# Last stage of a two-layer graph network: sums, bias and residual formed in PSUM by TensorE, layer norm read from PSUM

**Trace summary.** The page is one execution under the profiler, slowest core; times in us unless marked ns, Lnnn a source line. Parts: engine busy times, 40 slices in busy tenths (PEclk is TensorE's granted clock), DMA queues, the critical chain, the costliest instruction groups (busy, mean ns, idle before and its releaser), DMA issues.

```text
span 1860.0 us, 58342 instructions
## 1 busy us (share of the span) xinstructions
PE 978.7 (53%) x16034; PEld 856.1 (46%) x16034; DVE 1396.4 (75%) x3714; ACT 920.9 (50%) x2802; POOL 1224.1 (66%) x1225
## 2 busy tenths in 40 slices
PE   0447787777767699377651454544545299400000
PEld 0336666666656588255541454544545288300000
DVE  2458999989998799899951454555555399599998
ACT  0387676766666433277762323333233233566663
POOL 0777777777775288555547777777777477754442
PEclk9777888888898799665675666666666599755555
DMA  2234555545554333255543444444444343233332
GB/s 58 42 73 112 128 120 128 123 116 123 122 120 104 94 99 99 87 197 198 199 161 78 96 104 105 111 100 108 104 104 112 74 107 101 77 107 105 110 111 80
DMA packets 278212, 204.39 MB, mean 110 GB/s; under 512 B 94470, under 2 KB 246461, under 8 KB 278142
## 3 DMA queue, kind: packets, MB, share of 16 engines
q1 hardware_dynamic: 235774, 165.84, 31.2%
q0 software_dynamic: 25088, 25.74, 8.0%
q10 hardware_dynamic: 17280, 11.99, 2.5%
HBM read 125.32 MB, written 77.73 MB: 109 GB/s over the span
## 4 chain that ended last, share of the span: by engine, by line
POOL 32%; DVE 24%; issue 20%; ACT 5%; DMA 5%; DVEq 4%; PE 4%; POOLq 2%; SPq 2%; ACTq 1%
POOL work L546 20%; POOL acc L298 9%; DVE work L1084 4%; DVE work L1069 3%; DVE work L946 2%; DVEq L293 2%; DMA work<-in_x 2%; POOL work L505 2%; DVE work L1074 2%; DVE onehot L890 2%; DVE acc L1005 1%; DVE work L957 1%; DVE work L947 1%; DMA idx_now<-idx 1%; PE bank L1177 1%
## 5 line engine op out<-in xcount | busy, mean ns | idle before, releaser
L1136 PE MATMUL bank<-steprow,onehot 128*128 128x65 bf16 (+1 forms) x14208 | 586.3, 207 | 327.1 <-DVE onehot L890 274.4
L1136 PEld LDWEIGHTS bank<-steprow,onehot 128*128 128x128 bf16 x14208 | 555.0, 107 | 358.4 <-DVE acc L298 190.4
L505 POOL DMA_INDIRECT work<-in_x,idx_now x392 | 426.8, 1089 | 164.0 <-issue 113.1
L546 POOL DMA_INDIRECT work<-hs_dram,idx_now x392 | 380.6, 971 | 133.6 <-issue 119.1
L298 POOL TENSOR_TENSOR acc<-acc,work 128x260 f32 (+1 forms) x240 | 194.6, 811 | 115.0 <-ACT work L656 51.9
L718 ACT ACTIVATE work<-work,ewe 128x64 f32<-128x64 f32 x392 | 98.9, 335 | 309.7 <-DMA work<-hs_dram,idx_now 309.7
L918 DVE TENSOR_TENSOR work<-work 128x520 f32<-128x520 f32 x98 | 67.6, 690 | 237.5 <-ACT work L598 237.3
L911 DVE TENSOR_SCALAR onehot<-node_of,rel 128x512 bf16<-128x512 bf16 x480 | 233.5, 563 | 12.9 <-PE bank L1136 12.7
L890 DVE TENSOR_SCALAR onehot<-node_of,rel 128x512 bf16<-128x512 bf16 x704 | 234.9, 375 | 0.0
L298 DVE TENSOR_TENSOR acc<-acc,bank 128x260 f32 (+1 forms) x352 | 147.6, 419 | 59.3 <-issue 50.2
L656 ACT ACTIVATE work<-bank 128x260 f32<-128x260 f32 (+1 forms) x240 | 91.0, 386 | 165.6 <-PE bank L1136 104.7
(11 more groups left out here) (183 smaller groups left out, 1781.5 us busy)
## 6 DMA issues: line engine op xcount, KB each, us to landing
steprow<-rows_dram SPq DMA_DIRECT2D x472, 97.5 KB
rows_dram<-work SPq DMA_DIRECT2D x98, 390.0 KB, 3.7
x_dram<-work SPq DMA_DIRECT2D x49, 256.0 KB, 2.0
hs_dram<-work SPq DMA_DIRECT2D x49, 256.0 KB, 2.2
work<-x_dram SPq DMA_DIRECT2D x49, 256.0 KB, 2.7
work<-in_ef SPq DMA_DIRECT2D x97, 128.0 KB
work<-in_x SPq DMA_DIRECT2D x48, 256.0 KB, 2.8
out<-work SPq DMA_DIRECT2D x48, 256.0 KB, 2.2
```

Source lines behind the costliest of these rows:

```text
L505: nc.gpsimd.indirect_dma_start(g1[u][:, o:o + D], None, x[:, :], bass.IndirectOffsetOnAxis(ap=idx_now[u][:, n:n + 1], axis=0)).then_inc(s_ ...
L546: nc.gpsimd.indirect_dma_start(g3[u][:, n * D:(n + 1) * D], None, hs_d[:, :], bass.IndirectOffsetOnAxis(ap=idx_now[u][:, n:n + 1], axis=0) ...
L1136: last = T.matmul(u[:, q, 0:cols], onehot[:, n, t, q * P:(q + 1) * P], steprow[:, 4 * v + n, t, part, 0:cols], start=(t == 0 and part == 0 ...
```

**Old kernel.**

- time, median of 3 runs: 1857.93 us (1852.25 to 1860.38)
- the profiled execution: its own time, and its span: 1861.82 us, 1860.0 us
- last stage: first ScalarE scaling to the end of the span: 1612.7 to 1860.0 us
- busy from 1660 to 1820 us: DVE, ACT, POOL, PE: 151.7, 99.7, 76.1, 0 of 160 us
- granted TensorE clock from 1640 us on (1 is 2.4 GHz): 0.50
- wait of VectorE between a batch's last statistic and their aggregate: 0.16 us

**Task.**

```python
# N = E = 50000, D = 64
edge_index = stack([src, dst])
x = layernorm(x + L0(x, edge_attr_64, src, dst, W0, b0))          # first layer
# second layer, L1:
norm = dinv[src] * ew * dinv[dst]                                  # with self loops
out  = segment_sum((x @ W1.T)[src] * norm[:, None], dst) + bias
out  = where(out > 0, out, prelu_w * out)
x = layernorm(x + out)                                             # the last stage ends here
```

**Modification.** TensorE now multiplies the scaled sums of a batch by the identity into one of four PSUM banks, and adds the bias there as a second product: three bf16 parts of the bias row, prepared ahead of the stage, against a matrix of ones. ScalarE reads the negative part from PSUM. GpSimd forms `(1 - slope) * negative part + x1` in two instructions, and a third TensorE product by the identity adds it to the bank. VectorE reads the statistics from PSUM, and normalises with two instructions over 512 columns, a subtraction that reads PSUM and a multiplication in SBUF. The lags of the stages change too: VectorE's normalisation from 7 to 4, ScalarE's inverse deviation from 6 to 4 and its negative part from 2 to 1.

```diff
-            staged(sp, (8, store_out, 4), (0, load_x1, 4))
+            staged(sp, (7, store_out, 4), (0, load_x1, 4))
 ...
-            def add_bias(b, u, i):
-                pool.wait_ge(S["o_sc"], b + 1)
-                nc.gpsimd.tensor_tensor(nodes(b), nodes(b), b1r[:, :].unsqueeze(1).broadcast_to([P, 8, D]), ALU.add).then_inc(S["o_b"], 1)
-
-            def add_x1(b, u, i):
-                pool.wait_ge(S["o_y"], b + 1)
+            def with_x1(b, u, i):
+
+                pool.wait_ge(S["o_neg"], b + 1)
+                pool.wait_ge(s_x1in[u], 16 * (i + 1))
+                if not first(b):
+                    pool.wait_ge(S["o_z"], b - 1)
                 held(pool)
-                nc.gpsimd.tensor_tensor(nodes(b), nodes(b), xdt[u].rearrange("p (n f) -> p n f", f=D), ALU.add).then_inc(S["o_z"], 1)
-
-            staged(pool, (4, add_x1, 2), (1, add_bias, 2))
+                nc.gpsimd.tensor_scalar(xdt[u % 2], xds[u % 2], omslo, None, ALU.mult).then_inc(S["o_t"], 1)
+                pool.wait_ge(S["o_t"], b + 1)
+                nc.gpsimd.tensor_tensor(xdt[u % 2], xdt[u % 2], xin[u], ALU.add).then_inc(S["o_y"], 1)
+            staged(pool, (1, with_x1, 4))
 ...
             def negative_part(b, u, i):
 
-                act.wait_ge(S["o_b"], b + 1)
+                act.wait_ge(S["o_v"], b + 1)
                 if not first(b):
                     act.wait_ge(S["o_y"], b - 1)
-                held(act)
-                nc.scalar.activation(xds[u].rearrange("p (n f) -> p n f", f=D), accn[:, bass.ds(8 * b, 8), 0:D], ACT.Relu, scale=-1.0).then_inc(S["o_neg"], 1)
+                nc.scalar.activation(xds[u % 2], v_p[u][:, :], ACT.Relu, scale=-1.0).then_inc(S["o_neg"], 1)
 ...
-            staged(act, (6, inverse_deviation, 2), (2, negative_part, 2), (0, scale_sum, 2))
+            staged(act, (4, inverse_deviation, 2), (1, negative_part, 4), (0, scale_sum, 2))
 ...
+            V.memset(ones3, 1.0)
+            V.memset(bsel, 0.0)
+            link(V.tensor_copy(brest, b1r[:, :]))
+            for part in range(3):
+                link(V.tensor_copy(bparts, brest))
+                V.scalar_tensor_tensor(bsel, bparts, ident[:, part:part + 1], bsel, ALU.mult, ALU.add)
+                link(V.tensor_tensor(brest, brest, bparts, ALU.subtract))
+            V.tensor_copy(bias3.rearrange("p (n f) -> p n f", f=D), bsel[0:3, :].unsqueeze(1).broadcast_to([3, BATCH, D]))
 ...
-            def with_x1(b, u, i):
-
-                dve.wait_ge(S["o_neg"], b + 1)
-                dve.wait_ge(s_x1in[u], 16 * (i + 1))
-                if not first(b):
-                    dve.wait_ge(S["o_z"], b - 1)
-                V.scalar_tensor_tensor(xdt[u % 2], xds[u % 2], omslo, xin[u], ALU.mult, ALU.add).then_inc(S["o_y"], 1)
-
             def statistics(b, u, i):
 
                 dve.wait_ge(S["o_z"], b + 1)
-                if not first(b):
-                    dve.wait_ge(S["o_out"], b - 1)
+                held(dve)
                 for n in range(BATCH):
-                    last = V.bn_stats(stats[u][:, n, :], at(accn, BATCH * b + n)[:, :, 0:D].rearrange("p n f -> p (n f)"))
+                    last = V.bn_stats(stats[u % 2][:, n, :], v_p[u][:, n * D:(n + 1) * D])
 ...
-                for n in range(BATCH):
-                    last = V.tensor_scalar(x1s[u][:, n * D:(n + 1) * D], at(accn, BATCH * b + n)[:, :, 0:D].rearrange("p n f -> p (n f)"),
-                                           mv[u % 2][:, n, 0:1], inv[u % 2][:, n:n + 1], ALU.subtract, ALU.mult)
-                last.then_inc(S["o_out"], 1)
-
-            staged(dve, (7, normalise, 4), (3, with_x1, 4), (5, statistics, 2))
+                y = x1s[u].rearrange("p (n f) -> p n f", f=D)
+                V.tensor_tensor(y, v_p[u][:, :].rearrange("p (n f) -> p n f", f=D),
+                                mv[u % 2][:, :, 0].unsqueeze(2).broadcast_to([P, BATCH, D]), ALU.subtract).then_inc(S["o_cen"], 1)
+                dve.wait_ge(S["o_cen"], b + 1)
+                V.tensor_tensor(y, y, inv[u % 2].unsqueeze(2).broadcast_to([P, BATCH, D]), ALU.mult).then_inc(S["o_out"], 1)
+
+            staged(dve, (3, statistics, 4), (4, normalise, 4))
 ...
+            def values(b, u, i):
+                pe.wait_ge(S["o_sc"], b + 1)
+                if not first(b, 4):
+                    pe.wait_ge(S["o_cen"], b - 3)
+                held(pe)
+                v = v_p[u][:, :].rearrange("p (n f) -> p n f", f=D)
+                T.matmul(v, ident, accn[:, bass.ds(8 * b, 8), 0:D], start=True, stop=False, skip_group_check=True)
+                T.matmul(v_p[u][:, :], ones3, bias3, start=False, stop=True, skip_group_check=True).then_inc(S["o_v"], 1)
+
+            def residual(b, u, i):
+                pe.wait_ge(S["o_y"], b + 1)
+                T.matmul(v_p[u][:, :], ident, xdt[u % 2], start=False, stop=True, skip_group_check=True).then_inc(S["o_z"], 1)
+            staged(pe, (2, residual, 4), (0, values, 4))
```

More of the change, by code:

```diff
@@ L214, in gnn_kernel @@
         epst, omslo = cb.take(1), cb.take(1)
+        ones3 = cb.take(P // 2, 3).bitcast(BF16)
+        bias3 = cb.take(4 * D, 3).bitcast(BF16)
+        bparts = cb.take(D // 2).bitcast(BF16)
+        brest = cb.take(D)
+        bsel = cb.take(D)
         rows3_w = [cb.take(8 * R) for _ in range(2)]
@@ L225, in gnn_kernel @@
         h_p = bank[2:4]
+        v_p = bank[0:4]
         names = """passed pads nat_d nat_s nat_w flags_d misc_d consts_d weights_d dch src_ready ppe0 ppe1 ppe2 cst16 sources
@@ L230, in gnn_kernel @@
         rc_ready q_ready w_ready captured fix_row fix_pe fix_q fix_a fix_store deg_max dinv_sqrt z1 z z_sum z_cen z_sq
-        z_sum2 z_var z_std z_rstd x1_t x1_tc hsp hs_out hs_acc x1m p3_clear o_sc o_b o_neg o_y o_z o_st o_mv o_ln o_inv o_out""".split()
+        z_sum2 z_var z_std z_rstd x1_t x1_tc hsp hs_out hs_acc x1m p3_clear o_sc o_v o_neg o_t o_y o_z o_st o_mv o_ln o_inv o_cen o_out""".split()
         S = {n: sem("s_" + n) for n in names}
@@ L1073, in statistics @@
                 for n in range(BATCH):
-                    last = V.bn_aggr(mv[u][:, n, :], stats[u][:, n, :])
+                    last = V.bn_aggr(mv[u % 2][:, n, :], stats[u % 2][:, n, :])
                 last.then_inc(S["o_mv"], 1)
@@ L1226, in _ @@
             late_sets(ph[1])
+            pe.wait_ge(S["p3_clear"], 1)
+            def values(b, u, i):
[10 more added lines that the diff above has]
+            staged(pe, (2, residual, 4), (0, values, 4))
 def kernel(x, src, dst, edge_attr_64, edge_weight, L0_gnn_W, L0_gnn_b, L1_gnn_W, L1_gnn_bias, L1_gnn_prelu_w):
```

**Effect.** Slower: a run takes 0.69% more time than it did.

The changed kernel takes 1868.98 us (median; 1866.44 to 1874.36), against 1857.93 us before: the ratio is 1.0069, with a 95% interval of 1.0042 to 1.0095. It is slower, where faster was forecast. The profiled execution took a span of 1872.4 us (before 1860.0 us).

A forecast was written before the change was run, and what follows sets the result against it. The prediction took VectorE to set the old 4.85 us turn and a ScalarE-TensorE loop the new one, at 4.4 us. 49 turns times (4.4 - 4.85) gives -22 us, plus some 2 for bias parts: 1838 us, range 1818 to 1876.

The forecast's parts named there:

- What bounded the kernel: Last stage before the change: VectorE alone sets the turn, repeating every 4.85 us with next to no gap.
- The new loop: Last stage: ScalarE's negative part and scaling and TensorE's values wait on each other; 4.2 us at full clock, 5.3 at half.
- the handovers: Three handovers in the loop between ScalarE and TensorE, some 0.15 us each.
- the loop's shadow: Last stage: residual product, GpSimd's two operations and inverse deviation fit beside the loop between ScalarE and TensorE.
- The clock: TensorE's clock in the last stage: a mixture of full and half, mostly full, giving 4.4 us a turn.
- The other side that it named: Last stage at half clock throughout: 5.3 us a turn, kernel near 1878 us; slower by over 0.5% had chance 0.20.
- The time forecast: Whole kernel: 1838 us, range 1818 to 1876; faster by over 0.5% had chance 0.60.
- The sum's other terms: Last stage: 49 turns times (4.4 - 4.85), bias parts some 2 us more, filling and draining about cancelling.
- filling and draining: Start and end of the last stage's pipeline: with shorter lags, their effects about cancel.
- The preparation of the bias parts: Work ahead of the last stage, put at some 2 us added to the kernel.
- VectorE's saving: VectorE's work in a last-stage turn falls from 4.85 us to 3.4, with 3.9 allowed for GpSimd working beside it.

**Why the prediction was wrong.**

**The main cause.** The change closed a loop between ScalarE and TensorE. In ScalarE's queue the negative part of batch c-1 stands ahead of the scaling of batch c; it waits for TensorE's values of c-1, and TensorE's values of c wait for the scaling. So the 0.6 and 2.0 us of ScalarE's two stages and the values' products, 2.60 us at half clock, run one after the other once per batch: 5.44 us a turn where the kernel before had 4.85. Over all batches, turns at full clock included, that is 5.06 us a batch against 4.44, and the kernel became 11 us slower. Swapping the two stages in ScalarE's queue, with nothing else changed, brought it from 1868.98 to 1784.45 us, and a batch from 5.06 to 3.22 us; the clock rose to 1.00 with it, which by the run told below is worth 31 of these 85 us.

The Trainium skill says of ScalarE, VectorE and GpSimd that their queues "are strict FIFO" (PSUM — Partial Sum Buffer, Engine vs sequencer instructions). The trace agrees: the scaling waited 2.51 us behind a negative part whose values were not there, though its own sums had long been ready.

**What bounded the kernel: right.** The prediction had VectorE setting the old turn of 4.85 us, and the chain of waits before the change stays on VectorE's lines, but for a fifth without a wait that the profile shows.

**The new loop: right.** The prediction named it, with its order of work. It put it at 4.2 us at full clock and 5.3 at half; the trace of the changed kernel has turns of 4.28 and 4.44 us at full clock and of 5.44 us at half. In the 5.44 us the products took 2.60 us where 2.35 were put, ScalarE 2.50 where 2.53 were put, and the handovers 0.34 in place of 0.45. That the residual product lies in the loop's shadow was right too: cut to 8 columns, it left the turn at 5.44 us.

**The clock: the step that failed.** The prediction expected "a mixture, mostly fast" and 4.4 us a turn. The mixture was mostly slow: the granted clock was 0.67 from 1660 to 1760 us, a third of that time at full speed, and 0.62 over the stage. A batch took 5.06 us, which over 49 batches is 32 us more than forecast. Products that nobody reads, put into TensorE's gap, held the clock at 1.00; then a batch took 4.34 us and the kernel 1837.95 us. So the clock is worth 31 us in this loop. Why it alternated in the changed kernel stays open.

The prediction read one row of the middle layer norm, TensorE busy 8.89 of 10 us at a clock of 0.50, and used it only for the risk. That stage as a whole, in the kernel before, pointed the same way:

```profile
790.00:960.00 170.00, 121.52 (x552) 97.56 (x552) 159.86 (x297) 127.51 (x499) 92.96 (x86) 0.65 0.59 200
```

A mean of 0.65 is under a third of the time at full speed. With that share the prediction's own 4.2 and 5.3 us give about 4.9 us a turn, an estimate from this row, and its sum then shows no gain. The other side that it named, the loop at half clock and 1878 us, is close to what came; by its own sum, 49 times (5.3 - 4.85) plus 2, that side would be 1882 us, and either lies beyond the range that it gave.

**The time forecast, met by luck at full clock.** The 1837.95 us of the run with the clock held are the time forecast, to the microsecond, but not by the forecast's sum. It took 22 us from the turns. In that run the time from the first to the last scaling was only 4.9 us shorter than before the change, what follows the last scaling 15.1 us shorter, and the stage began 2.7 us earlier.

**The sum's other terms.** Forty-nine turns times the difference to 4.85 us took a turn from the middle of the old stage for all of it; over all batches the old scaling went at 4.44 us, since the first ones ran ahead while the pipeline filled (one every 2.43 us from 1617.1 to 1624.4 us), and 29.6 us of other work followed the last one. The prediction let filling and draining cancel. In truth the scaling now takes 30.0 us longer and what follows the last one 13.4 us less. The preparation of the bias parts runs on VectorE from 965.8 to 968.6 us, near the 2 us put for it; whether it lengthens the kernel is not shown, for the stage began 4.2 us earlier than before.

**VectorE's saving: real, and worthless there.** From 1660 to 1760 us VectorE was busy 61 us in place of 95, about 3.1 us a turn in place of 4.6; the prediction had put 3.4 and allowed 3.9. It spends the rest waiting for the residual product (2.21 us of a turn of 5.44). With the loop opened it is busy 94 of 100 us again, and a batch takes 3.22 us: only then is the saving cashed.

**What was ruled out.** TensorE's amount of work does not set the turn: with its residual product cut to 8 of 512 columns (the rest of the residual left out) the kernel got slower, 1890.03 us at a clock of 0.50. GpSimd's two instructions don't either: with the joining of x1 on VectorE again, as the last stage of its turn, a batch took the same 5.06 us and the kernel 1866.22 us. What the swapped order would be worth at half clock was not measured, since the clock was at 1.00 as soon as the loop was open.

**What to carry to other kernels.**

When a change moves a step of a software pipeline to another engine, write out each engine's queue for one turn and follow every wait: where a stage that waits for another engine stands ahead of a stage that feeds that same engine, the turn is at least the sum of both engines' parts, however idle all of them look. Put the stage that feeds others first; swapping two stages in ScalarE's queue was worth 85 us here, the clock's share included, and when VectorE did the joining of x1 again, doing it first in the turn cost 86 us over doing it last. And price a product that enters such a loop at the mean clock that was granted to TensorE over a whole stage with waits in the same trace, not at the clock of its dense stretches.

**What was not expected of the hardware.**

The granted clock could not be told from how busy TensorE was: at 75 of 100 us busy it was 0.67 in the changed kernel and 1.00 with the two stages of ScalarE swapped. The length of the waits doesn't tell it either. From 1620 to 1640 us of the changed kernel TensorE was busy 17.3 of 20 us, with one wait of 0.67 to 0.68 us a turn, at a clock of 0.50; with the swapped order, from 1660 to 1760 us, one wait of 0.69 to 0.88 us a turn went with 1.00. No run here shows what decides it.

What the changed kernel's rows show is the order of events. At half clock the wait before the values was mostly 0.83 or 1.00 us. Each time the clock rose, the products shrank and the next wait grew to between 1.78 and 1.98 us, and after two turns at most the clock was at half again. Whether these waits brought it down is not shown; with products that nobody reads in that gap it stayed at 1.00.

On GpSimd the multiplication of 512 fp32 columns by one scalar per partition took 1.56 us in the changed kernel, longer than its addition of two tensors of that size, 1.26 us. The Trainium skill calls one-input elementwise work on GpSimd "roughly line-rate" and two-input work about twice as slow as VectorE (GPSIMD Engine Reference, Engine selection). The second agrees with 1.26 us against VectorE's 0.69 for a multiplication of two inputs of that size; the first does not fit, since the operation with one tensor took longer than that with two.
